# Embedding amid the low halves of the transform, negated sines on GpSimd, first gates by channel halves

### What is the reference?

```python
h = relu(layernorm(x))                       # (16, 1024, 256)
h1 = relu(bn1(conv1d(h, conv1_w)))           # width 1
x_conv = relu(bn2(conv1d(h1, conv2_w, 17 taps)) + h)
s = h @ w_se.T + b_se                        # 3 numbers per node
dist = |s_n|^2 + |s_m|^2 - 2 s_n.s_m
A = exp(-dist) * adj
msg = relu(h @ w_msg.T + b_msg)
x_nmp = A @ msg
gi = concat(x_conv, x_nmp) @ w_ih.T + b_ih   # r, z, n gates of a GRU
gh = h @ w_hh.T + b_hh
r, z = sigmoid(gi_r + gh_r), sigmoid(gi_z + gh_z)
x = x + (1 - z) * tanh(gi_n + r * gh_n) + z * h
```

### Which lines change?

The embedding of a batch leaves the end of the batch before, and is put between the low halves of chunks 3 and 4 of its own batch. ScalarE no longer writes the negated high sines; GpSimd makes them from the high halves, beside the low ones. The first gates, which took all messages and then all of the convolution, take each in two halves of 128 input channels, with a wait for each half. The diff, nearly whole:

```diff
             def minus(b):
                 for lo, hi in MINUS:
-                    pool.wait_ge(x_done, CHUNKS * b + hi)
                     cut = slice(IN_CHUNK * lo, min(IN_CHUNK * hi, WINDOWS))
                     n = cut.stop - cut.start
-                    for c in range(C):
-                        f = c * REAL + sine(1)
-                        nc.gpsimd.tensor_tensor(XN_lo[:, c * SINES:(c + 1) * SINES, cut], X_lo[:, f:f + SINES, cut],
-                                                minus_one[:].unsqueeze(2).to_broadcast([P, SINES, n]), ALU.mult).then_inc(pool_minus, 1)
+                    for dst, src, done in ((XN_hi, X_hi, act_x), (XN_lo, X_lo, x_done)):
+                        pool.wait_ge(done, CHUNKS * b + hi)
+                        for c in range(C):
+                            f = c * REAL + sine(1)
+                            nc.gpsimd.tensor_tensor(dst[:, c * SINES:(c + 1) * SINES, cut], src[:, f:f + SINES, cut],
+                                                    minus_one[:].unsqueeze(2).to_broadcast([P, SINES, n]), ALU.mult).then_inc(pool_minus, 1)
...
                                          ACT.Copy).then_inc(act_x, 1)
-                    nc.scalar.activation(XN_hi[:, :, IN_CHUNK * j:IN_CHUNK * j + n].rearrange("p (c f) w -> p c f w", c=C),
-                                         ps[:, BANK_DFT[j % 4], 0:C * REAL * n].rearrange("p (c f w) -> p c f w", c=C, w=n)[:, :, sine(1):REAL],
-                                         ACT.Copy, scale=-1.0).then_inc(act_minus, 1)
...
             def window_low(b, j):
-                dve.wait_ge(act_minus, CHUNKS * b + j + 1)
+                dve.wait_ge(act_x, CHUNKS * b + j + 1)
...
-                for j in range(CHUNKS):
+                for j in range(4):
+                    window_low(b, j)
+                embedding(b)
+                for j in range(4, CHUNKS):
                     window_low(b, j)
                 if not first(b):
                     add_rows(b - 1)
...
                 if not last:
                     for t in range(5, T):
                         message(b + 1, t)
-                    embedding(b + 1)
...
             for t in range(T):
                 message(0, t)
-            embedding(0)
             batches(dve, body)
...
                         if s == 0:
-                            pe.wait_ge(pool_minus, C * len(MINUS) * (b + 1))
+                            pe.wait_ge(pool_minus, 2 * C * len(MINUS) * (b + 1))
...
                 gate(BANK_Z[0], D, from_h, both, True, False)
-                pe.wait_ge(n_done, 4 * (b + 1))
-                gate(BANK_R[0], 0, from_n, both, False, False)
-                gate(BANK_Z[0], D, from_n, both, False, False)
+                for k in range(C):
+                    pe.wait_ge(n_done, 4 * b + 3 + k)
+                    gate(BANK_R[0], 0, from_n[k:k + 1], both, False, False)
+                    gate(BANK_Z[0], D, from_n[k:k + 1], both, False, False)
                 gate(BANK_IN[0], 2 * D, from_n, both, True, False)
-                pe.wait_ge(xc_done, 4 * (b + 1))
-                gate(BANK_R[0], 0, from_c, both, False, True)
-                done(pe_r, both)
-                gate(BANK_Z[0], D, from_c, both, False, True)
-                done(pe_z, both)
-                gate(BANK_IN[0], 2 * D, from_c, both, False, True)
+                for k in range(C):
+                    pe.wait_ge(xc_done, 4 * b + 2 * (k + 1))
+                    gate(BANK_R[0], 0, from_c[k:k + 1], both, False, k == C - 1)
+                    if k == C - 1:
+                        done(pe_r, both)
+                    gate(BANK_Z[0], D, from_c[k:k + 1], both, False, k == C - 1)
+                    if k == C - 1:
+                        done(pe_z, both)
+                    gate(BANK_IN[0], 2 * D, from_c[k:k + 1], both, False, k == C - 1)
                 done(pe_in, both)
```

More of the change, by code:

```diff
@@ L887, in build @@
         act_x = sem("act_windows_high")
-        act_minus = sem("act_minus_sines_high")
         act_cp = sem("act_products_copied")
@@ L927, in build @@
         pool_rstd = sem("pool_rstd")
-        pool_minus = sem("pool_minus_sines_low")
+        pool_minus = sem("pool_minus_sines")
         pool_mlo = sem("pool_mlo")
```

### What did one profiled run look like?

One profiled execution on the slowest core, in us unless ns is written; L12 is line 12 of the kernel. 1 busy time (PEld: TensorE's weight loads), 2 busy tenths in 40 slices (PEclk: granted clock), 3 DMA queues, 4 the chain that ended last, 5 costly groups with the idle time before them and its releaser, 6 DMA issues.

```text
span 2176.1 us, 55140 instructions
## 1 busy us (share of the span) xinstructions
PE 2006.2 (92%) x21584; PEld 1322.6 (61%) x21584; DVE 1625.6 (75%) x3549; ACT 1063.2 (49%) x1963; POOL 637.3 (29%) x574
## 2 busy tenths in 40 slices
PE   5978999999899999999899999999899999999998
PEld 4776566574656557474656657475665747465663
DVE  5265968687686968788696867778696877869685
ACT  2346354454545445364545446464545545454552
POOL 2003223240423224051322415142332405132340
PEclk7898999999999999999999999999999999999999
DMA  7431103030212103030210303031120303121021
GB/s 247 124 93 60 49 31 98 20 118 20 90 40 67 61 21 119 20 108 21 83 57 19 110 20 115 16 97 40 56 74 20 118 20 100 30 79 59 11 79 39
DMA packets 110802, 144.30 MB, mean 66 GB/s; under 512 B 9657, under 2 KB 75577, under 8 KB 110522
## 3 DMA queue, kind: packets, MB, share of 16 engines
q1 hardware_dynamic: 107019, 137.72, 20.0%
q10 hardware_dynamic: 3504, 2.79, 0.5%
HBM read 118.78 MB, written 21.70 MB: 65 GB/s over the span
## 4 chain that ended last, share of the span: by engine, by line
issue 58%; POOL 23%; PE 10%; DVE 5%; DMA 1%; ACT 1%; POOLq 1%; SPq 0%; DVEq 0%; ACTq 0%
POOL a_lo L1065 14%; POOL m_lo L1058 3%; POOL spectrum L1051 3%; POOL a_hi L1071 2%; PE ps L1904 2%; PE ps L1843 2%; POOL rstd L1041 1%; PE ps L674 1%; PE ps L1830 1%; PE ps L719 1%; DMA w_raw<-in_weights 1%; PE ps L749 1%; DVE spectrum L1424 1%; PE ps L1752 0%; PE ps L775 0%
## 5 line engine op out<-in xcount | busy, mean ns | idle before, releaser
L1065 POOL TENSOR_TENSOR a_lo<-E,a_hi 128x512 f16<-128x512 f32 x256 | 353.1, 1389 | 312.4 <-ACT a_hi L1146 311.3
L1843 PE MATMUL ps<-spectrum,wf_hi 128*128 128x65 f16 x7936 | 398.4, 193 | 0.0
L1843 PEld LDWEIGHTS ps<-spectrum,wf_hi 128*128 128x128 f16 x7936 | 381.0, 97 | 17.0
L1843 PE MATMUL ps<-spectrum,wf_lo 128*128 128x65 f16 x3968 | 384.2, 193 | 0.0
L1843 PEld LDWEIGHTS ps<-spectrum,wf_lo 128*128 128x128 f16 x3968 | 361.0, 97 | 28.4
L1410 DVE SCALAR_TENSOR_TENSOR E<-E,adj 128x512 f32<-128x512 f32 x256 | 216.9, 852 | 88.1 <-DMA adj<-in_adj_t 52.0
L1904 PE MATMUL ps<-xc,w_hi 128*128 128x512 f16 x768 | 212.9, 379 | 25.1 <-DVE xc L1563 25.1
L1137 ACT ACTIVATE E<-ps,nsq 128x512 f32<-128x512 f32 x256 | 173.6, 684 | 116.5 <-PE ps L1815 112.6
L1146 ACT ACTIVATE a_hi<-E 128x512 f16<-128x512 f32 x256 | 160.7, 628 | 118.3 <-DVE E L1410 118.0
L1071 POOL TENSOR_TENSOR a_hi<-h_hi,a_lo 128x512 f32<-128x512 f16 x64 | 73.9, 1165 | 492.8 <-ACT a_lo L1207 492.8
L1830 PE MATMUL ps<-a_hi,m_hi 128*128 128x512 f16 x512 | 194.0, 379 | 5.0 <-DVE xc L1421 5.0
(11 more groups left out here) (221 smaller groups left out, 4506.4 us busy)
## 6 DMA issues: line engine op xcount, KB each, us to landing
adj<-in_adj_t SPq DMA_DIRECT2D x256, 256.0 KB, 2.8
xrow<-in_x SPq DMA_DIRECT2D x16, 896.0 KB
tr<-in_x SPq DMA_DIRECT2D x32, 256.0 KB, 2.8
out<-c2f SPq DMA_DIRECT2D x32, 256.0 KB, 2.5
out<-tr SPq DMA_DIRECT2D x32, 256.0 KB, 2.9
w_raw<-in_weights SPq DMA_DIRECT2D x34, 128.0 KB, 3.6
turned_taps_d<-turned_taps SPq DMA_DIRECT2D x17, 256.0 KB, 3.7
tap_units<-turned_taps_d SPq DMA_DIRECT2D x9, 476.0 KB
```

The source lines that it names most:

```text
L1065: nc.gpsimd.tensor_tensor(a_lo[:, j % T], E[:, j % E_RING], a_hi[:, j % T], ALU.subtract).then_inc(pool_alo, 1)
L1843: ins = nc.tensor.matmul(dst, wt[:, w, m * P:(m + 1) * P], data[:, v, 0:WINDOWS], start=(n == 0), stop=(n == count - 1))
```

### How long did it take before?

| | before |
|---|---|
| time, median of 3 | 2173.73 us (2172.14 to 2174.96) |
| profiled execution, its own time | 2177.85 us |
| its span | 2176.1 us |
| PE busy | 2006.2 us (92%) |
| VectorE (DVE) busy | 1625.6 us (75%) |
| ScalarE (ACT) busy | 1063.2 us (49%) |
| GpSimd (POOL) busy | 637.3 us (29%) |

### What was predicted before the run?

PE, busy for 92% of the span, was taken to bound the kernel. The sum was 2173.7 - 24 (gates) + 0 (the rest), some 2151 us, between 2132 and 2170, with chances of 0.85 faster, 0.06 no change, 0.09 slower.

### Did it help?

Run time went up by 1.2%.

The changed kernel takes 2199.26 us (median of 4 runs, 2196.99 to 2202.15) against 2172.93 us of the kernel before on the same chips. The ratio is 1.0115, with a 95% interval of 1.0099 to 1.013: slower by 26 us. The profiled execution took 2201.41 us, with a span of 2199.6 us.

The account below looks back on a forecast made before the run.

Parts of the forecast that it names:

- VectorE's work up to the last low half is the same, only its order differs: Wait for chunk 0's low half, 43.2 us in all: moves more than it goes, 0.6 us won to 0.6 lost per batch, counted zero.
- the embedding's 3.6 us: VectorE's time for the embedding ahead of the four low halves, read from the profile before, 1054.63 to 1058.20.
- the doubled negations: GpSimd's last negations grow from 2.29 to about 4.6 us, partly ahead of the last low halves; the products' first real part covers the rest.
- ScalarE's relief: ScalarE's lighter work was claimed to lie off the path; no time was counted for it.
- The gates: First gates, PE's wait for the convolution's low halves, 25.1 us in all: nearly all goes, 16 x 1.5 = 24 us won.
- The strongest slower way: PE idle some 4 us ahead of chunk 8, clock falls, doubled negations hold first products: 2 us lost per batch against 1.5 won, 2182 us.

### Why was the prediction wrong?

**The main cause.** I predicted 2151 us, some 22 us faster. The kernel became 26 us slower because GpSimd's negations run at the same time as the embedding in its new place and hold up VectorE's small instructions. Shown: with the embedding where the change put it, but each negation cut to one column (a kernel that leaves most of the negating out), the embedding takes 2.69 us and not 5.55, and the kernel 2138.2 us and not 2199.3, 61 us less. With the embedding back at its old place it takes 2147.1 us, though GpSimd has the doubled work there too; and with GpSimd held back until the embedding is done, the embedding's instructions are as short as with the cut negations (a cast of 902 ns takes 181). Neither GpSimd's amount of work nor the embedding's place costs this by itself: they cost it together.

**How 2.86 us per batch become 61 us.** VectorE loses 16 x 2.86 = 46 us in the embedding. The last of the nine chunks of the transform, chunk 8, whose bank is free only behind the embedding, passes this on to PE: PE's wait there is 65.6 us against 20.4 with the cut negations. A PE that has stood for 4.4 us then has a granted clock of 0.67 over the next 5 us, against 1.00 over much the same work behind a wait of 1.6 us with the cut negations. So it goes in most batches: over the 5 us behind each of the 14 waits of 4.3 to 4.5 us the clock was 0.50 to 0.73, and with the cut negations it was 1.00 behind 12 of the 13 waits of 1.5 to 1.6 us. PE is busy 2016.9 us for the same matmuls against 1993.3, 23.6 us more. Between the two kernels the waits at chunk 8 grow by 45.2 us, the waits amid the products of distances and messages by 4.7, those for the copy of the embedding's second turned stack shrink by 10.4; with the 23.6 us this makes 63 us, the difference of the two spans (2199.6 and 2136.5).

**The step that failed: "VectorE's work up to the last low half is the same, only its order differs".** I took the embedding's 3.6 us from the profile of before as a constant, moved it, and counted zero for the windows: what chunk 4 wins, chunk 8 and the stacks lose. The embedding took 5.55 us in its new place, the wait ahead of chunk 8 came to 65.6 us, and this term with the doubled negations and ScalarE's relief, put at zero in all, lost 62 us (2137.3 us with the gates' part alone, 2199.3 with all). The order by itself did come out near zero: with the negations cut to one column the wait ahead of chunk 4 fell from 43.2 to 31.4 us and that for the second stack's copy from 19.2 to 11.1, and chunk 8's came to 20.4, 0.5 us lost in all 16 batches. A duration in a profile holds for what ran beside it. Even the 3.6 us (3.7 with its last two instructions, which end at 1058.35 and not at 1058.20) were not bare: two of the subtractions took 654 and 542 ns there, beside GpSimd's message halves, and take 192 and 193 ns with nothing long beside them. In the new place GpSimd had twice the work just while the embedding runs, since chunks 0 to 3 release both: their high halves GpSimd (at 824.28 us in one batch), their low halves the embedding (at 825.17). I looked at GpSimd's doubled work only for when it ends. That was right as far as it goes (PE never waits for the negations in the changed kernel) and beside the point. The Trainium skill ("SBUF — State Buffer", section "Who interferes with whom") says that a VectorE instruction with two SBUF inputs, or a copy, cast or tensor-scalar in a two-port mode, fully blocks on a shared port pair behind a GpSimd instruction that reads SBUF and was issued first, and that tensor-reduce on trn2 does not. The trace agrees, though it does not show the port mode of the casts: from the cut negations to the whole ones the subtraction went from 192 to 863 ns, the cast from 181 to 902, the tensor-scalar from 200 to 649, and the reduction stayed at 179; the two instructions that began just ahead of a negation kept 0.17 us.

**The gates: right, and too small.** I expected 24 us from taking the convolution's channel halves as they come. Alone they gave 36 us (2137.3 against 2173.2). The 25.1 us of wait went; in addition PE was busy 13.8 us less for the same matmuls in the profiled executions. 7 us of that lie in the long matmuls of the windows (131.4 to 124.4 us). A better clock is not shown to be the cause: the profiled executions had a mean granted clock of 0.972 against 0.968, but the nine executions of the kernel before that were timed beside it had 0.970 to 0.978. Why the gain is larger than the wait stays open.

**"ScalarE's relief lies off the path" was wrong.** With nine instructions fewer per batch ScalarE begins the windows' copies about 2 us later in the six batches behind a turn of the loop: 4.3 to 5.2 us of idle time and not 2.3 to 2.8. With the embedding at its old place, nine copies of one column given back to ScalarE made the kernel 14 us faster (2133.2 against 2147.1). In the changed kernel the late start cost part of a gain that the prediction had right, 1 to 2 us per batch ahead of chunk 4: PE's wait there fell from 3.2 to 1.65 us in batches not behind a turn, but in the six behind one it went from 11.3 us in all to 15.5; with the high sines left on ScalarE, and so no late start, it went to 0.3.

**The strongest slower way was the right picture with the wrong cause.** I named an idle PE of some 4 us ahead of chunk 8 with a falling clock, and 2182 us. The wait came, 4.4 us, and the clock fell; its other half, the doubled negations holding the first products, did not come (PE has no wait for them in the changed kernel). I gave it little chance, since I saw no reason for the embedding to be longer than its rows said.

**What is left of the change.** Split gates, high sines on GpSimd, ScalarE filled and the embedding at its old place take 2133.2 us. With the embedding amid the low halves and the high sines left on ScalarE the kernel takes 2162.9 us: two negations per batch still meet the embedding then, and two of its instructions are still 755 and 861 ns long. A cure that only delays GpSimd until the embedding is done failed: 2225.5 us, since the first products then wait 3.7 us per batch for the negated sines and PE's clock falls to 0.50 behind that.

### What carries over to other kernels?

Before small VectorE instructions are moved, look at what GpSimd runs at the new place. A duration is to be taken from a stretch in which the same neighbours run, and two engines that start from the same event will run side by side. A change made of several parts is worth taking apart, for here one part won 36 us and the other two lost 62 together, though one by itself lost 10 and the other 26. A wait of PE is to be priced with the stretch behind it, in which the granted clock may be low.

### What did the runs show of the hardware?

- VectorE instructions of 0.17 to 0.20 us took 0.64 to 0.90 us in the mean beside GpSimd's tensor-tensor instructions of 0.79 to 0.99 us, and in the batch shown ended 0.03 to 0.05 us behind the end of one of them; those of GpSimd on 480 elements took 991 ns in the kernel before and in the changed one. GpSimd can be the one that is longer: with its negations held back behind the embedding, one of 360 elements took 1.24 us (at 963.64) and not 0.79 while VectorE ran `E<-E,adj` with two inputs (from 963.02, two instructions, 2.40 us).
- Fewer instructions went with a later start. ScalarE with 1819 instructions instead of 1963 started 2 us later behind each of the loop's turns, and filled up to 1963 again, with copies of one column, it did not; one instruction queue carried 101 packets and 95. The Trainium skill ("Runtime: NRT & Kernel Launch", section "Instruction fetch mechanics") says that a taken branch whose target isn't in the engine's window of two pages has to fetch the page first; six packets more for six late starts fit it, but that the queue is ScalarE's is not shown.
